# Side work shared by block length, two query products in one half group, and spike counts moved behind feed-forward evacuations in a fused attention and spiking feed-forward layer

### Which function is being tuned?

```python
xn = layernorm(x)                                     # per token
q = einsum('bnhd,hed->bnhe', xn by 16 heads of 16, Wq)
scores = einsum('bnhe,bmhe->bhnm', q, q) * 4          # queries are keys and values too
s = (softmax(scores) @ q) reshaped @ Wp.T + bp
h = square(relu(xn @ W_fc.T))                         # 256 -> 1024
y = h @ W_proj.T                                      # 1024 -> 256
mem = 0
repeat 5 times:
    reset = mem > 1
    mem = 0.9 * mem + y - reset
    spikes += mem > 1
out = x + s * silu(spikes / 5)
```

### What was edited?

Five edits. `slot_starts` divides a half group's columns over its turns by `SHARE`, the number of tiles of each block, where it divided evenly before: 4-tile turns get more pieces and 3-tile turns fewer. `PLAIN` now names the half group and which of its turns: Q 3 goes to the last turn of the half group whose first has Q 2 (turn 25, where it was 26), and C 0 and C 1 each one turn earlier (26 and 27). `BANK` moves Q 3 to bank 0 and C 0 and C 1 to banks 1 and 2. Due times of VectorE move: the spike counts of groups 0 and 1 of the second layer, their gates and combines, the bias of PROJ 1, and `split_sums` behind units 3 and 5. Two of ScalarE's tanh move from turns 27 and 33 to turns 30 and 35.

```diff
--- before.py
+++ after.py
@@ -41,6 +41,7 @@
 
 LAG = 7
 BLOCKS = {0: 3, 3: 4, 7: 3, 10: 3, 13: 3}
+SHARE = [3, 4, 3, 3, 3]
 TURNS = [(2 * TT * unit + at, length) for unit in range(UNITS) for at, length in BLOCKS.items()]
 LAP = 2
 BASES = (0, 64)
@@ -99,11 +100,12 @@
 
 
 
-BANK = {FC: [k % KF % 3 for k in range(16)], Y: [1, 2, 1, 2], PROJ: [2, 0, 2, 0], XT: [0, 0, 2, 0], Q: [1, 2, 0, 1], C: [2, 0]}
+BANK = {FC: [k % KF % 3 for k in range(16)], Y: [1, 2, 1, 2], PROJ: [2, 0, 2, 0], XT: [0, 0, 2, 0], Q: [1, 2, 0, 0], C: [1, 2]}
 TERMS = ((0, 0), (0, 1), (1, 0))
 PIECES = {FC: 6, Y: 48, PROJ: 12}
 COLUMNS = {FC: 2, Y: 1, PROJ: 1}
-PLAIN = [(XT, 2), (XT, 3), (Q, 0), (Q, 1), (Q, 2), (Q, 3), (C, 0), (C, 1)]
+PLAIN = [(XT, 2, 0, 0), (XT, 3, 1, 0), (Q, 0, 2, 0), (Q, 1, 3, 0), (Q, 2, 4, 0), (Q, 3, 4, -1), (C, 0, 5, 0), (C, 1, 6, 0)]
+
 
 
 
@@ -138,10 +140,13 @@
 
 def slot_starts(begin, end, lengths):
 
+
+    share = [SHARE[i % len(BLOCKS)] for i in range(begin, end)]
     at, slot, starts = 0, begin, []
     for n, length in enumerate(lengths):
         upto = max(slot + 1, begin + round((at + length) / sum(lengths) * (end - begin)))
-        starts += [(at + length * i / (upto - slot), slot + i) for i in range(upto - slot)]
+        own = share[slot - begin:upto - begin]
+        starts += [(at + length * sum(own[:i]) / sum(own), slot + i) for i in range(upto - slot)]
         at, slot = at + length, upto
     return starts
 
@@ -185,8 +190,8 @@
         if n == 1:
             whole = [(XT, k, (8 if first else 11) + k) for k in range(2)]
         if n == 2:
-            at = [index for start, index in starts for half in range(9) if abs(start - 12 * half) < 1e-6]
-            whole = [(kind, k, at[half]) for half, (kind, k) in enumerate(PLAIN)]
+            at = [[index for start, index in starts if 12 * half - 1e-6 <= start < 12 * half + 12 - 1e-6] for half in range(9)]
+            whole = [(kind, k, at[half][which]) for kind, k, half, which in PLAIN]
         for kind, k, slot in whole:
             if not (exact and kind == C):
                 slots[slot].append((1, kind, k, None, 0, True, True))
@@ -817,7 +822,7 @@
                             nc.scalar.activation(w_proj16[:, 0, :, :], proj_stage, ACT.Copy, scale=WS).then_inc(proj_split, 1)
 
                 def body(b, parity, first, last):
-                    tasks = [(0, 27), (1, 33)]
+                    tasks = [(0, 30), (1, 35)]
                     if not first:
                         tasks = [(-2, 4), (-1, 17)] + tasks
                     after = [(k, int(placed(first, last, turn))) for k, turn in tasks]
@@ -1104,7 +1109,7 @@
                         if kind == Y and (last or k < 2):
                             tasks.append((at + 0.001 * k, y_out, (b, k, bank)))
                         if kind == PROJ:
-                            tasks.append((at + 0.005, add_bias, (b + offset, k, bank)))
+                            tasks.append((usual(31.9) if offset == 0 and k == 1 else at + 0.005, add_bias, (b + offset, k, bank)))
                         if kind == XT:
                             tasks.append((at, x_split, (b + 1, 1 - parity, k, bank)))
                         if kind == Q:
@@ -1119,9 +1124,9 @@
                             (14.6, spikes, (b - 1, 3, (0, 1))), (15.6, spikes, (b - 1, 3, (2, 3, 4))), (18.6, gate, (b - 1, 3)),
                             (9.6, combine, (b - 1, 2)), (19.2, combine, (b - 1, 3)))]
                     tasks += [(usual(at), task, args) for at, task, args in (
-                        (25.3, spikes, (b, 0, (0, 1))), (26.6, spikes, (b, 0, (2, 3, 4))), (28.6, gate, (b, 0)),
-                        (31.9, spikes, (b, 1, (0, 1))), (32.6, spikes, (b, 1, (2, 3, 4))), (34.6, gate, (b, 1)),
-                        (30.4, combine, (b, 0)), (35.2, combine, (b, 1)))]
+                        (28.3, spikes, (b, 0, (0, 1))), (29.3, spikes, (b, 0, (2, 3, 4))), (31.7, gate, (b, 0)),
+                        (32.3, spikes, (b, 1, (0, 1))), (33.3, spikes, (b, 1, (2, 3, 4))), (36.7, gate, (b, 1)),
+                        (31.8, combine, (b, 0)), (36.8, combine, (b, 1)))]
                     if last:
                         for k in range(2, 4):
                             tasks.append((36.6 + (k - 2), spikes, (b, k, range(SPIKE_STEPS))))
@@ -1143,7 +1148,7 @@
                             tasks.append((at, take_sums, (of, which)))
                             tasks.append((at + 0.01, normalise, (of, which)))
                             if which % 2:
-                                wait_for = {-1: 1.1, 1: 0.8, 3: 3.0, 5: 0.6}[unit]
+                                wait_for = {-1: 1.1, 1: 0.8, 3: 3.4 if not last else 1.0, 5: 2.3}[unit]
                                 tasks.append((at + wait_for, split_sums, (of, which // 2)))
                                 tasks.append((at + wait_for + 0.01, turn_sums, (of, which // 2)))
                     for _, task, args in sorted(tasks, key=lambda task: task[0]):
```

### Where does the old version spend its time?

How to read it: one execution, slowest core, us unless ns; L and a number is a source line. 1 busy time by engine, 2 the same in 40 slices (tenths; PEclk the granted TensorE clock), 3 DMA queues, 4 the chain that set the end, 5 groups by cost and what they waited for, 6 DMA issues and landing times.

```text
span 2522.7 us, 67856 instructions
## 1 busy us (share of the span) xinstructions
PE 2421.5 (96%) x25532; PEld 1012.2 (40%) x25532; DVE 1518.7 (60%) x2573; ACT 2003.7 (79%) x2129; POOL 731.5 (29%) x681
## 2 busy tenths in 40 slices
PE   5999999999999999999999999999999999999997
PEld 2334344343444434344343443434444343443343
DVE  5456555666555675655766556665556755557563
ACT  3888788787887878788787887878888788887785
POOL 5123321333312333222333213332223332223420
PEclk8999999999999999999999999999999999999998
DMA  3011120211202011030110302112020120301200
GB/s 122 30 53 51 33 88 18 73 31 46 75 18 81 24 60 60 18 103 18 52 52 28 93 18 73 31 43 78 18 79 25 55 67 18 100 14 57 72 18 27
DMA packets 61505, 127.64 MB, mean 51 GB/s; under 512 B 15873, under 2 KB 17154, under 8 KB 58754
## 3 DMA queue, kind: packets, MB, share of 16 engines
q1 hardware_dynamic: 61186, 123.25, 15.6%
HBM read 89.11 MB, written 34.08 MB: 49 GB/s over the span
## 4 chain that ended last, share of the span: by engine, by line
PE 83%; DVE 8%; issue 5%; ACT 3%; POOL 0%; DMA 0%; DVEq 0%; ACTq 0%; SPq 0%; POOLq 0%
PE acc L639 35%; PE scores L666 19%; PE aux L560 12%; PE aux L551 11%; ACT e L828 3%; PE aux L566 2%; PE aux L608 2%; PE aux L542 1%; DVE q_hi L879 1%; DVE cnt L956 1%; DVE acc_t L990 1%; DVE r L938 1%; PE aux L620 1%; DVE q_lo L881 1%; DVE res L999 0%
## 5 line engine op out<-in xcount | busy, mean ns | idle before, releaser
L828 ACT ACTIVATE e<-scores 128x1024 f32<-128x1024 f32 x2048 | 1960.8, 1025 | 457.9 <-PE scores L666 454.3
L639 PE MATMUL acc<-e,v_ones 128*32 128x512 f32 (+1 forms) x10240 | 1012.8, 513 | 1.1 <-DVE acc_t L969 0.4
L666 PE MATMUL scores<-query_stack,key_stack 49*128 49x512 f16 x4096 | 686.1, 382 | 32.0 <-ACT e L828 24.3
L1204 POOL TENSOR_TENSOR r_squared<-r 128x512 f32<-128x512 f32 x256 | 267.0, 1043 | 952.5 <-DVE r L938 939.6
L551 PE MATMUL aux<-xn_t,w_fc 64*128 64x512 f16 x2976 | 439.0, 376 | 22.8 <-DVE q_lo L881 21.4
L560 PE MATMUL aux<-w_proj,h_t 64*128 64x256 f16 x6144 | 443.6, 270 | 5.4 <-issue 5.4
L639 PEld LDWEIGHTS acc<-e,v_ones 128*32 128x32 f32 x10240 | 267.4, 109 | 448.5 <-issue 369.5
L666 PEld LDWEIGHTS scores<-query_stack,key_stack 49*128 49x128 f16 x4096 | 162.0, 93 | 627.8 <-ACT e L828 517.4
L560 PEld LDWEIGHTS aux<-w_proj,h_t 64*128 64x128 f16 x6144 | 333.4, 94 | 109.7 <-issue 6.4
L1207 POOL TENSOR_TENSOR h_t<-r_squared,h_t 128x512 f16<-128x512 f32 x256 | 311.3, 1216 | 38.7 <-POOL r_squared L1204 1.7
L969 DVE STREAM_TRANSPOSE acc_t<-acc 128x512 f32<-128x512 f32 x128 | 91.4, 714 | 250.4 <-PE acc L639 250.2
(11 more groups left out here) (74 smaller groups left out, 1040.7 us busy)
## 6 DMA issues: line engine op xcount, KB each, us to landing
key_stack<-q_scratch SPq DMA_DIRECT2D x384, 64.0 KB
query_stack<-q_scratch SPq DMA_DIRECT2D x384, 64.0 KB
x_tok<-x SPq DMA_DIRECT2D x16, 1024.0 KB, 5.0
x_out<-x SPq DMA_DIRECT2D x32, 512.0 KB, 3.8
out<-x_out SPq DMA_DIRECT2D x32, 512.0 KB, 2.7
q_scratch<-q_hi SPq DMA_DIRECT2D x32, 256.0 KB
q_scratch<-q_lo SPq DMA_DIRECT2D x32, 256.0 KB
query_stack<-c_scratch SPq DMA_DIRECT2D x128, 4.0 KB
```

Source lines behind the costliest of these rows:

```text
L639: ins = nc.tensor.matmul(acc[STRIP * n:STRIP * (n + 1), cols], v_ones[:, j, G * g + n, :], e[:, tile, n % 2, cols], start=j == 0 and low = ...
L666: return nc.tensor.matmul(bank, key_stack[base:base + 49, at, j * P:(j + 1) * P], query_stack[base:base + 49, at, half * HALF:(half + 1) * ...
L828: nc.scalar.activation(e[:, tile % NE, :, :], scores[tile % 2][:, :, :], ACT.Exp, scale=4.0 if exact else SCORE_SCALE).then_inc(s.exp_done, 1)
L1204: nc.gpsimd.tensor_tensor(r_squared[:, :], tile, tile, ALU.mult).then_inc(s.rsq_set, 1)
```

### What were the times without the change?

| | before |
|---|---|
| median of 3 runs | 2524.0 us (2522.96 to 4640.69) |
| profiled execution's own time | 2524.53 us |
| its span, first to last instruction | 2522.7 us |
| TensorE matmul busy | 2421.5 us, 96% of the span |
| ScalarE busy | 2003.7 us, 79% |
| VectorE busy | 1518.7 us, 60% |
| GpSimd busy | 731.5 us, 29% |
| TensorE clock granted, mean share | 0.993 |

### Did it help?

Faster: a run takes 0.64% less time than it did.

| | before | after |
|---|---|---|
| median of the runs | 2525.4 us | 2508.45 us (2506.43 to 2509.55) |
| ratio | | 0.9936, interval 0.9922 to 0.9950 |
| profiled execution, its span | 2524.5, 2522.7 | 2508.0, 2506.2 |
| a middle batch (mean of 14) | 153.46 | 152.19 |

The median of before is here that of the four runs taken beside the changed kernel, one of them the 4640.69 us of the table before; the median of the other three is 2524.0, and the ratio leaves the long one out. A middle batch is the distance from the first sums of the second batch to those of the last, divided by 14: (2348.45 - 200.00) / 14 before, (2333.06 - 202.45) / 14 after. The forecast was 2505 (2493 to 2519) and a change within 2%. Both hold. The experiments show that one of the reasons did not.

The account below looks back on a forecast made before the run. TensorE, busy 96% of the span, was taken to bound the kernel, so time is the sum of its turns. -1.00 - 0.38 = -1.38 us a batch, times 14 = -19.3, first and last cancelling: 2505 us, range 2493 to 2519.

Parts of the forecast that it names:

- Turns 25 to 28: Middle batches: changes of +1.55, -0.22, -1.70 and -0.63 us from moving Q 3, C 0 and C 1, sum -1.00 a batch.
- The wait ahead of Q 3: Turn 25: Q 3 in bank 0 waits 1.09 us until Q 2's q_lo has left that bank.
- The rival that Q 3 doesn't wait: Turn 25: VectorE reaches Q 2 about 1.1 us earlier, turn 25 takes 3.71, total 2488; chance 0.10.
- the one of new bank waits: C 0 behind FC 12, C 1 behind FC 13: bank waits eat the gain, 2512 or 2519 us; chance 0.06.
- Moved tasks ... All at 0: Moved comparisons, gates, combines, bias, splits, tanh and x_out transfers: nothing waits behind them at their new place, cost 0.
- Sharing: Pieces divided by block length: turns 37 to 39 -0.33, eight 3-tile turns -0.16, turn 11 +0.11, sum -0.38 us a batch.
- the rival of full 4-tile turns: Turns 16, 31 and 36 each lose 0.11 to 0.2 us from added pieces, total 2510 to 2514; chance 0.14.
- The eight 3-tile turns near their floor: Turns 10, 13, 14, 15, 18, 32, 34, 35 fall from 3.28 toward 3.26 us, -0.16 together.
- First and last batch: First: Q 3's bank wait +2.3, some 0.6 returned; last: earlier split -0.8, eight turns -0.9; they cancel, +1.7 - 1.7.
- the no-wait case: Turn 25 without Q 3 waiting: 2488 us, chance 0.10; the range was said to reach down to half of it, 2493.
- The slower rival: Turn 30's tanh waits for the five comparisons and stops ScalarE's exponentials; 2538 us at 2.4 past the gap; chance 0.02.
- The lock between VectorE and GpSimd: Moved comparisons each wait a whole GpSimd instruction, 1.85 us each, tanh about 1 us late, 2519 us; chance 0.03.

Follow-up runs that it names:

- the extra instruction: The changed kernel with one more VectorE instruction (128x512, into a buffer nobody reads) ahead of unit 3's split: 2515.8 us, ratio 0.9966.

### Why was the prediction right or wrong?

**Turns 25 to 28** were forecast at 4.8, 5.2, 4.1 and 3.49 and measured at 4.81, 5.19, 4.11 and 3.50. The wait ahead of Q 3 was forecast at 1.09 and is 1.05. This part of the working holds, price and place. The rival that Q 3 doesn't wait is excluded, and so is the one of new bank waits: turns 26 to 28 have the length of their work.

**The step that failed is "Moved tasks ... All at 0".** It priced what could wait behind the comparisons at their new place and never asked what had waited behind them at the old one. They were 4 us of VectorE's queue ahead of Q 3's pair, and taking them away is worth 1.7 us a batch, 14 times, by itself (2500.7 us). The prediction booked that on the C products taking Q 3's place. The number came out right because in the changed kernel both parts are there: whichever is credited, turn 27 is 4.1. The sum could hold with this wrong because no term of it asks which part does the work; in that the number owes something to luck. The credit matters for what to do next. By my booking the move of Q 3 brings 1.0 a batch; by the runs it costs 0.7, until the split gives way.

**Sharing** was forecast at -0.38 and brings 0.27 to 0.32. The turns came as forecast: 3.39 three times, 5.14 for turn 11, 4.60 for 16, 31 and 36. This excludes the rival of full 4-tile turns in the middle batches; at the ends of the program it is real, with 0.22 in turn 16 of the first batch and 0.18 in turn 31 of the last. The gap is in two terms. The eight 3-tile turns near their floor give about 0.11 together, not 0.16. And turn 39 at the end of each pass of the loop, in every second middle batch but the last, takes 3.65 to 3.75 before and 3.66 to 3.75 after, with 24 pieces or with 22: six times 0.11 that I had counted are not there.

**First and last batch** were forecast to cancel, +1.7 and -1.7. The first comes to +1.7 from turn 8 on: turn 20 by 2.33 as forecast, turn 21 less 0.47, turn 25 less 0.21, turn 16 more 0.22, which I left out, and turn 8 less 0.11. The last comes to -0.7 and not -1.7: the gain of 0.81 in turn 25 is there, and seven turns fall by 0.11, where eight were counted, but the comparisons ahead of unit 4's sums take 0.71 back in turn 26, and turn 31 grows by 0.18. That is the mis-sized term; I looked for what the comparisons hold up in the middle plan alone. The middle batches gave 17.9 and not 19.3. These two, 1.0 and 1.4, are most of the 2.8 us between the forecast 2505.2 and the profiled 2508.0. The rest lies outside the batches' plan: the stretch up to turn 8 of the first batch took 0.8 longer, the stretch behind the last turn 0.4 less. Of the 0.8, turn 2 of the first batch has 0.57. Its windows, before and after:

```profile
61.76:65.18 3.42, 3.42 (x42) 1.53 (x41) 0.00 (x0) 2.42 (x3) 0.00 (x0) 0.94 0.44 117
```

```profile
61.98:65.97 3.99, 3.99 (x43) 1.61 (x41) 0.00 (x0) 2.43 (x3) 0.00 (x0) 0.81 0.57 125
```

It follows the granted clock of this stretch (0.94 before, 0.81 after, the number behind GpSimd's count) and not the edits: over the twelve traces it takes 3.26 where the clock was 1.00 and up to 4.10 where it was 0.79.

**The range.** Its lower end was called half of the no-wait case and given as 2493. Half way from 2505 to 2488 is 2496.5, so 2493 lies nearer to the full case. Nothing came of it: the measured time is at 2508.

**The slower rival** had the right mechanism and nearly the right exchange rate: of a wait of 1.96 us for a tanh, 1.83 go into the turn. In the changed kernel it stays away: the comparisons' last three, timeline of VectorE and ScalarE in the fourth batch,

```profile
623.10 3.25 DVE L961 SCALAR_TENSOR_TENSOR cnt<-y_sb,cnt 128x512 f32<-128x512 f32 x3
...
625.06 2.85 ACT L833 ACTIVATE e<-scores 128x1024 f32<-128x1024 f32 x3 [0.64 <-PE scores L671]
```

end at 626.35, while ScalarE is at turn 30's exponentials until about 627.8: 1.4 us of room.

**The lock between VectorE and GpSimd** (the Trainium skill, "SBUF — State Buffer", on the two separate sides) is borne out in its mechanism: in the earlier trace rows L990 starts at 601.66 beside an L1207 that runs to 602.65, and ends at 603.19, 0.54 after it, as if it had stood still until then. This holds throughout: in the changed kernel's trace, 78 of L961's 256 comparisons start while a GpSimd instruction runs, and each of them ends 0.55 after it; the other 178 take 0.69. The rival's size (1.85 each, 2519 us) was too large because a comparison waits for the rest of one GpSimd instruction and not for a whole one, and ends 0.55 behind it and not 0.69, and because GpSimd is not always there: of the four long ones two took 1.5 us, and the last three took 3.25 together where 3 x 1.85 was feared.

### What carries over to other kernels?

When a task is moved in a strictly ordered queue, price both places: what will wait behind it where it goes, and what waited behind it where it was. When a change has several parts that may remove the same wait, the sum can be right with the wrong part credited; only a kernel with one part alone tells, and here it led to 17 us more. A bank given twice in a row needs the evacuation queue looked at, not the distance in turns.

### What did the runs show of the hardware?

What a VectorE instruction pays when it starts while a GpSimd instruction runs depends on what it reads. These are the changed kernel's, all of 128x512 (alone, or beside GpSimd):

| VectorE reads | alone | beside GpSimd |
|---|---|---|
| two tiles of SBUF (L961, L995) | 0.69 us | ends 0.55 us after GpSimd's, up to 1.54 us in all |
| one tile of SBUF (L993, L958) | 0.42 us | ends 0.28 us after GpSimd's |
| a PSUM bank (L943, L949) | 0.65 to 0.69 us | the same |

So a duration of 0.69 can hide a wait: the extra instruction, the split's first half and L958 take 0.69 beside GpSimd and 0.42 alone. The other way round, GpSimd's L1212 takes 1.15 to 1.17 us in most places and 1.26 to 1.43 where it starts while an L961 runs. Which instruction of a row pays is set by where GpSimd's starts fall in it: the extra one moved the long wait from the split's second half (1.53, then 0.69) to its first (0.69, then 1.38), and cost 0.46 in all. With the split behind Q 2's pair, its two halves took 0.8 us less together. I had not expected the turns of a middle batch to repeat to 0.02 us over 14 batches in every one of these kernels (but for turn 39 at the end of a pass, and a turn 1 or 6 here and there that is 0.04 to 0.08 longer), so that a mean difference of 0.02 us in a turn can be read from one trace.
